# Causal masks added by VectorE while it takes the maximum, and GpSimd splitting q and k of the later attentions

### Which function is being tuned?

```python
x = layernorm(x + attention0(x))        # causal, 16 heads of 8
x = layernorm(x + experts0(x))          # 8 experts, top 2, relu
x = layernorm(x + attention1(x))        # causal, q and k by low-rank products, 16 heads of 8
x = layernorm(x + experts1(attention2(x)))  # attention2 not causal, heads of 4; experts with exact gelu, x0.3
# attention: softmax(scale * q @ k.T, masked above the diagonal if causal) @ v
```

### What does the change do?

The two diagonal chunks of a causal head had four 128 x 128 products each, and a product that put the mask in the bank ahead of them. The change takes the mask product away and lays the 36 blocks out anew: still 9 chunks of 512 columns, now 12 products instead of 18 and the two masks. A piece that ends at the diagonal (8 in a head) has its mask, which holds zeros and a triangle of large negative values, added by VectorE in the instruction that also takes the maximum, and the sum goes back to the bank; the other four pieces are reduced as before. The maxima of a tile are two instead of three. For the 16 items of q and k of the second and third attention, ScalarE copies the product with its bias to fp32 in SBUF and the shared bank is free; GpSimd then does two casts and two subtractions. VectorE's rest and ScalarE's second part drop out there. The first attention's q and k are split as before.

```diff
         self.causal = causal
         if causal:
-            diagonal = [[(i, i, 1) for i in range(4 * c, 4 * c + 4)] for c in range(2)]
-            self.by_query = diagonal + [
-                [(7, 0, 4)], [(7, 4, 3), (1, 0, 1)], [(6, 0, 4)], [(6, 4, 2), (2, 0, 2)],
-                [(5, 0, 4)], [(5, 4, 1), (3, 0, 3)], [(4, 0, 4)]]
-            self.maxima = 3
+            self.by_query = [
+                [(3, 0, 4)], [(7, 0, 4)], [(7, 4, 4)], [(6, 0, 4)], [(6, 4, 3), (0, 0, 1)],
+                [(5, 0, 4)], [(5, 4, 2), (1, 0, 2)], [(4, 0, 4)], [(4, 4, 1), (2, 0, 3)]]
             self.by_key = [
                 [(i, i, 1, 3) for i in range(4)], [(0, 4, 4, 0)], [(1, 4, 4, 1)], [(2, 4, 4, 2)],
...
             self.adds = 3
         else:
             self.by_query = [[(i, 4 * c, 4)] for i in range(TB) for c in range(2)]
-            self.maxima = 2
             self.by_key = [[(j, 4 * half, 4, 2 * half + j % 2)] for two in range(0, TB, 2) for half in range(2)
                            for j in range(two, two + 2)]
             self.masked = ()
...
             self.adds = 1
         self.chunks = len(self.by_key)
-    def query_diagonal(self, c):
-        return self.causal and c < 2
+    def ends_at_diagonal(self, t, first, count):
+        return self.causal and first + count - 1 == t
 ATTENTIONS = [Attention(0, 8, 8, True), Attention(1, 8, 8, True), Attention(2, 4, 4, False)]
...
     def at(n):
         return later(place, offsets[n])
     put(at(0), ("qk", i))
-    put(at(1), ("qk", i + 1), ("second", i))
-    put(at(2), ("v", L, c), ("second", i + 1))
-    put(at(3), ("third", i), ("third", i + 1))
+    put(at(1), ("qk", i + 1), ("split", i))
+    put(at(2), ("v", L, c), ("split", i + 1))
     return at(3)
...
             nc.gpsimd.affine_select(out=ident[:], in_=ident[:], compare_op=ALU.not_equal, fill=1.0, base=0,
                                     pattern=[[-1, P]], channel_multiplier=1).then_inc(sem("identity"), 1)
             constant(nc.gpsimd.memset(ident16[:], 0.0))
-            constant(nc.gpsimd.memset(mask16[:], 0.0))
+            constant(nc.gpsimd.memset(future[:], 0.0))
             pool.wait_ge(sem("constants"), made[0])
             constant(nc.gpsimd.affine_select(out=ident16[:], in_=ident16[:], compare_op=ALU.not_equal, fill=1.0, base=0,
                                              pattern=[[-1, P]], channel_multiplier=1))
-            constant(nc.gpsimd.affine_select(out=mask16[:], in_=mask16[:], compare_op=ALU.is_ge, fill=LOWEST, base=0,
-                                             pattern=[[0, 4], [-1, P]], channel_multiplier=1))
+            constant(nc.gpsimd.affine_select(out=future[:, 3 * P:4 * P], in_=future[:, 3 * P:4 * P], compare_op=ALU.is_ge,
+                                             fill=LOWEST, base=0, pattern=[[-1, P]], channel_multiplier=1))
             constant(nc.gpsimd.memset(tile_max[:], LOWEST))
             constant(nc.gpsimd.memset(minus_half[:], -0.5))
             constant(nc.gpsimd.memset(qk[:, :, 0, :], 0.0))
...
                         nc.gpsimd.tensor_tensor(x_plus[:, tiles(c), :], x[:, tiles(c), :],
                                                 w_sb[f"bo{L}"][:].unsqueeze(1).to_broadcast([P, TPC, D]), ALU.add
                                                 ).then_inc(sem("biased"), 1)
-                    if kind == "third":
+                    if kind == "split":
                         L, c, w = item_of(which[0])
-                        third(which[0], L, w, tokens(c)).then_inc(sem("part3"), 1)
+                        split(which[0], L, w, tokens(c))
                     if kind == "root":
                         k, chunks = which
                         group = slice(TPC * chunks[0], TPC * (chunks[-1] + 1))
...
                                                 ).then_inc(sem("rstd"), 1)
                     if kind == "route_gate":
                         route_gate(*which)
+            def split(i, L, w, t):
+                wd = ATTENTIONS[L].width
+                taken(pool, "qk", i)
+                whole, (part1, part2, part3) = rest[0:wd, i % 4, :], (parts[w][0:wd, p, t] for p in range(PARTS))
+                link(nc.gpsimd.tensor_copy(part1, whole))
+                link(nc.gpsimd.tensor_tensor(whole, whole, part1, ALU.subtract))
+                link(nc.gpsimd.tensor_copy(part2, whole))
+                nc.gpsimd.tensor_tensor(part3, whole, part2, ALU.subtract).then_inc(sem("part3"), 1)
             def route_gate(f, b):
                 s = of_sequence(b)
...
             def second(i, L, w, t):
                 wd = ATTENTIONS[L].width
-                if L == 0:
-                    act.wait_ge(sem("rest"), i + 1)
-                else:
-                    taken(act, "qk", i)
+                act.wait_ge(sem("rest"), i + 1)
                 nc.scalar.activation(parts[w][0:wd, 1, t], rest[0:wd, i % 4, :], ACT.Copy).then_inc(sem("part2"), 1)
             def bias_of(L, w):
...
                         wd = ATTENTIONS[L].width
                         loaded(act, f"attn{L}")
                         full(act, step)
-                        nc.scalar.activation(parts[w][0:wd, 0, tokens(c)], SHARED[0:wd, :], ACT.Identity,
-                                             **bias_of(L, w)).then_inc(sem("part1"), 1)
-                    if kind == "second":
-                        L, c, w = item_of(which[0])
-                        second(which[0], L, w, tokens(c))
+                        ge(act, "part3", which[0] - 3 - 2 * NCH)
+                        nc.scalar.activation(rest[0:wd, which[0] % 4, :], SHARED[0:wd, :], ACT.Identity,
+                                             **bias_of(L, w)).then_inc(sem("taken"), 1)
                     if kind == "route_exp":
                         f, b = which
                         act.wait_ge(sem("route_in"), B * f + b + 1)
...
                 wd = ATTENTIONS[L].width
                 bias = qkv_weights(ATTENTIONS[L])[4 + w]
                 dve.wait_ge(sem("part1"), i + 1)
-                if L > 0:
-                    ge(dve, "part3", i - 3 - 2 * NCH)
-                elif i >= 4:
+                if i >= 4:
                     dve.wait_ge(sem(("third_q", "third_k")[w]), i % 2 + 1)
                 if bias is None:
                     return nc.vector.tensor_tensor(rest[0:wd, i % 4, :], ps[0:wd, :], parts[w][0:wd, 0, t], ALU.subtract)
...
                 dve.wait_ge(sem("scores_q"), i + 1)
                 if c == 0:
                     ge(dve, "neg_max", g - RING + 1)
-                if a.query_diagonal(c):
-                    ins = nc.vector.tensor_reduce(tile_max[:, hd.slot, 4 * c:4 * c + 4, 0],
-                                                  s1[:].rearrange("p (t k) -> p t k", k=P), AX.X, ALU.max)
-                else:
-                    at = 0
-                    for t, first, count in a.by_query[c]:
-                        which = (1 if a.causal else 0) + first // 4
-                        ins = nc.vector.tensor_reduce(tile_max[:, hd.slot, t, which:which + 1],
-                                                      s1[:, at:at + P * count], AX.X, ALU.max)
-                        at += P * count
+                at = 0
+                for t, first, count in a.by_query[c]:
+                    largest = tile_max[:, hd.slot, t, first // 4:first // 4 + 1]
+                    if a.ends_at_diagonal(t, first, count):
+                        ins = nc.vector.tensor_tensor_reduce(
+                            out=s1[:, at:at + P * count], in0=s1[:, at:at + P * count], in1=future[:, P * (4 - count):4 * P],
+                            scale=1.0, scalar=LOWEST, op0=ALU.add, op1=ALU.max, accum_out=largest)
+                    else:
+                        ins = nc.vector.tensor_reduce(largest, s1[:, at:at + P * count], AX.X, ALU.max)
+                    at += P * count
                 ins.then_inc(sem("max_taken"), 1)
                 if c == a.chunks - 1:
                     dve.wait_ge(sem("max_taken"), CHUNKS[g + 1])
                     ge(dve, "neg_parts", 4 * (g - RING + 1))
-                    nc.vector.tensor_reduce(neg_max[:, hd.slot, :], tile_max[:, hd.slot, :, 0:a.maxima], AX.X, ALU.max,
+                    nc.vector.tensor_reduce(neg_max[:, hd.slot, :], tile_max[:, hd.slot], AX.X, ALU.max,
                                             negate=True).then_inc(sem("neg_max"), 1)
             def normalise(i):
...
                         before = at_place_before(run, g, k)
                         if c == batch[2] and before is not None:
                             between(before)
-                        if c == batch[3] and before is not None:
-                            rests(before)
                     if k == 0 and g - 2 >= run.start and HEADS[g - 2].ends_group:
                         normalise(GROUP[g - 2])
                 return found
...
                         full(dve, step)
```

(22 more changed lines are left out.)

### What did one profiled run look like?

One profiled execution on the slowest core, in us unless ns is written; L12 is line 12 of the kernel. 1 busy time (PEld: TensorE's weight loads), 2 busy tenths in 40 slices (PEclk: granted clock), 3 DMA queues, 4 the chain that ended last, 5 costly groups with the idle time before them and its releaser, 6 DMA issues. The chain is left out here.

```text
span 1185.9 us, 24900 instructions
## 1 busy us (share of the span) xinstructions
PE 1100.3 (93%) x8850; PEld 599.2 (51%) x8850; DVE 872.5 (74%) x2067; ACT 773.2 (65%) x1543; POOL 266.9 (23%) x795
## 2 busy tenths in 40 slices
PE   8999999999999999999988998888888898899997
PEld 6566666656766666666655532221122221137775
DVE  5988888772434497888867889899999989904335
ACT  4476766766444447676676667888888778874443
POOL 4234333232002023433334321011010011000001
PEclk9999999999999999999999999999999989999999
DMA  7245431110001601343221311002111000000000
GB/s 193 67 115 149 106 87 42 32 32 2 1 1 30 162 21 33 96 101 96 68 76 32 66 37 37 18 12 36 37 36 32 17 12 17 7 1 1 10 10 18
DMA packets 39563, 57.65 MB, mean 49 GB/s; under 512 B 9409, under 2 KB 14993, under 8 KB 39057
## 3 DMA queue, kind: packets, MB, share of 16 engines
q1 hardware_dynamic: 39440, 56.06, 19.3%
HBM read 30.81 MB, written 24.64 MB: 47 GB/s over the span
## 5 line engine op out<-in xcount | busy, mean ns | idle before, releaser
L908 ACT ACTIVATE probs<-bank 128x512 f32<-128x512 f32 x1088 | 577.0, 601 | 228.9 <-PE bank L1360 228.0
L1024 DVE TENSOR_REDUCE tile_max<-bank 128x1 f32<-128x512 f32 (+3 forms) x1152 | 614.1, 593 | 37.2 <-PE bank L1345 31.8
L1345 PE MATMUL bank<-qk 125*128 125x128 bf16 (+2 forms) x1664 | 385.2, 309 | 49.8 <-DVE tile_max L1024 44.3
L1360 PE MATMUL bank<-qk 128*128 128x128 bf16 (+1 forms) x1664 | 383.5, 308 | 5.8 <-ACT probs L908 5.3
L1389 PE MATMUL bank<-probs,v_head 128*32 128x512 f32 (+3 forms) x3328 | 304.6, 455 | 0.1
L1345 PEld LDWEIGHTS bank<-qk 125*128 125x128 bf16 (+1 forms) x1664 | 132.8, 97 | 310.8 <-DVE tile_max L1024 237.6
L1194 DVE SCALAR_TENSOR_TENSOR acc<-bank,gate,acc 128x128 f32<-128x128 f32 x248 | 69.7, 344 | 148.9 <-PE bank L1515 148.9
L1389 PEld LDWEIGHTS bank<-probs,v_head 128*32 128x32 f32 x3328 | 139.7, 109 | 53.3 <-issue 30.3
L1360 PEld LDWEIGHTS bank<-qk 128*128 128x128 bf16 (+1 forms) x1664 | 132.9, 96 | 57.3 <-ACT probs L908 21.8
L928 ACT ACTIVATE probs<-bank,sb_b 128x512 f32<-128x512 f32 x128 | 80.9, 683 | 120.7 <-PE bank L1503 120.7
L1515 PEld LDWEIGHTS bank<-sb_w,probs 128*128 128x128 f32 x1024 | 123.0, 192 | 23.1 <-issue 22.5
(11 more groups left out here) (145 smaller groups left out, 646.9 us busy)
## 6 DMA issues: line engine op xcount, KB each, us to landing
qk<-qk_parts SPq DMA_DIRECT2D x160, 144.0 KB
qk_parts<-q_parts SPq DMA_DIRECT2D x48, 192.0 KB, 2.4
qk_parts<-k_parts SPq DMA_DIRECT2D x48, 192.0 KB, 3.0
qk_parts<-q_parts SPq DMA_DIRECT2D x24, 96.0 KB, 2.3
qk_parts<-k_parts SPq DMA_DIRECT2D x24, 96.0 KB, 2.9
sb_w<-in_w SPq DMA_DIRECT2D x8, 256.0 KB, 3.7
sb_w<-in_w SPq DMA_DIRECT2D x2, 1024.0 KB, 5.8
qk<-neg_rows SPq DMA_DIRECT2D x96, 6.0 KB
```

Of the source, the lines that this page charges most:

```text
L908: nc.scalar.activation(probs[:, hd.probs_place(c), :], S2[i % len(S2)][:], ACT.Exp, scale=hd.a.scale).then_inc(sem("probs"), 1)
L1024: ins = nc.vector.tensor_reduce(tile_max[:, hd.slot, t, which:which + 1], s1[:, at:at + P * count], AX.X, ALU.max)
L1345: ins = mm(s1[:, at:at + P * count], qk[hd.query_rows, hd.place, 0, P * t:P * (t + 1)], qk[hd.query_rows, hd.place, 1, P * k0:P * (k0 + co ...
L1360: ins = mm(s2[:, at:at + P * count], qk[hd.key_rows, hd.place, 1, P * j:P * (j + 1)], qk[hd.key_rows, hd.place, 0, P * q0:P * (q0 + count) ...
```

### How long did it take before?

| what | value |
|---|---|
| time, median of three | 1185.36 us |
| profiled execution: its own time, its span | 1187.64 us, 1185.9 us |
| TensorE products (PE) busy | 1100.3 us, 93% |
| VectorE (DVE) busy | 872.5 us, 74% |
| ScalarE (ACT) busy | 773.2 us, 65% |
| GpSimd (POOL) busy | 266.9 us, 23% |
| mask products (L1340) in the span | 128, 49.7 us busy |
| mask products from 150 to 250 us | 24, so 12 causal heads |
| weight loads of the scores by query (L1345) waiting for VectorE's maxima, 150 to 250 us | 7.6 us |
| the same in the whole span | 237.6 us |
| GpSimd's third part of q, k (L655), one | 1146 to 1262 ns |

### What was predicted before the run?

TensorE was taken to bound the two causal attentions, with VectorE close behind. From 1185 us, 17 for the mask products and 3 for the splits gave 1165, put at 1166 us, range 1152 to 1198.

### Faster or slower?

The edit saved 1.6% of the run time.

The changed kernel takes 1166.49 us (median of four runs, 1165.68 to 1167.47) against 1184.53 us for the kernel before (four runs too): a ratio of 0.9843, 95% interval 0.9822 to 0.9863, so 18 us or 1.6% faster. The profiled execution of after took 1166.3 us, its span 1164.6 us.

A forecast was written before the change was run, and what follows sets the result against it.

The forecast's parts named there:

- TensorE bounds the causal stages and VectorE is second: Two causal attentions, 150 to 250 us: TensorE busy 95.6%, VectorE close behind at 81.6%, about 6.8 us a head.
- 128 slots of 0.23 us, 29 us, are the most that the mask part can give: Causal heads: two mask products removed from each of 64 heads, 0.46 us a head, 29 us at most.
- VectorE needs 7.3 us a head after the change, so no head is under 7.6 us: Causal heads: VectorE's dearer work takes 7.3 us, at 96% busy at least 7.6; TensorE would allow 7.8.
- each masked instruction costs VectorE 60 ns more: Eight additions with a maximum per causal head, each estimated 60 ns dearer, so 0.5 us a head.
- a bit over half of the slot time comes back, 17 of 29 us: Causal heads: waits between TensorE and VectorE grow, so 0.26 us a head is gained, 17 us.
- fewer, wider products give nothing more: Causal diagonal chunks: fewer products gain nothing, since four of 128 columns take one 0.23 us slot as well.
- the splits give 3 us: q and k items: VectorE loses 16 instructions of 0.7 us, the shared bank frees one step sooner; 3 us or so.
- GpSimd's masks and maxima have slack: Causal window: GpSimd, 34% busy, can take some 4.5 us for each q and k item.
- The way to end slower: Causal heads: new instruction 0.2 us above the reduction, VectorE needs 8.4 us, head 8.75, about 1209 us; slower 0.20.

The follow-up runs named there:

- the splits alone: Kernel before with only the 16 items of q and k split by GpSimd from an fp32 copy, mask products and layout as before: 1182.70 us.

### Why was the prediction right, and which of its steps were not?

**The main cause.** In most heads of the causal attentions TensorE is what the time hangs on, and the change takes two mask products from each of 64 causal heads. With the masks alone moved to VectorE, q and k as before, the kernel took 1170.38 us, 14.1 us less than the 1184.5 of before. With the splits alone it took 1182.70. The whole change gives 18 us: 1166.49 us against a forecast of 1166, in its range of 1152 to 1198.

**Step: TensorE bounds the causal stages and VectorE is second.** It held. The second issue of every mask product made the kernel 23.8 us slower, while 0.5 us a head less work for VectorE, in a kernel without mask products, made it only 4.9 us faster by the medians.

**Step: 128 slots of 0.23 us, 29 us, are the most that the mask part can give** (a slot is the time from the start of a product to the start of the next). As a bound it held, but it was far off even with VectorE's work untouched: with the products left out and nothing in their place the kernel took 1163.18 us, 21.3 us less. Two slots are 0.43 us and not 0.46, so 27.5 us over 64 heads. In the 61 heads that the timelines separate, 45 became shorter by these 0.43 us, 19.7 us together. The other 16 gave 2.0 us in place of 6.9, as TensorE waited there for VectorE's maxima, for ScalarE, or for parts of the maxima or of q and k.

**Step: VectorE needs 7.3 us a head after the change, so no head is under 7.6 us.** This missed. It was worked out from 100 us that hold slow heads (8.3 us each), in which VectorE also has other work. In the whole first causal attention VectorE was busy 6.3 us a head before (195.6 us over 31). After the change 35 of the 61 heads took under 7.6 us, the commonest 6.8 to 7.3, and 33 were under it before.

**Step: each masked instruction costs VectorE 60 ns more.** This was too much. The masked form takes 24 ns more on average (694 for 683 ns at 512 columns). Its read of the accumulator, 140 ns, starts together with the next instruction. From start to start a masked piece takes 8 ns more at 512 or 384 columns, and some 50 ns more at 256 or 128 columns where a plain reduction follows. The same layout with plain reductions took 1164.18 us, so the masked instructions cost 1170.38 - 1164.18 = 6.2 us by the medians. Over the two causal attentions in the profiles it is 8.7 us, without 1.6 us that the plain kernel spent at the lower of the two clock levels.

**Step: a bit over half of the slot time comes back, 17 of 29 us.** It was 14.1 us, and that it came so near is in part luck. The forecast took 12 us off in one lump, for waits between two engines that are both near their limit. The runs show 8 us off with VectorE's work as before, and 7 more (1163.18 to 1170.38) with the masks on VectorE. The total of 1166, half a microsecond off, is luck: the mask part gave 3 us less than forecast, the splits 1 us more, and the kernel before took 1 us less.

The Trainium skill's page "VectorE: DVE Perf Modes", section "Two Vector instructions with no wait between them", says that an operation which also writes out its accumulator is two instructions, the main one and an accumulator read. The trace agrees: 512 reads stand beside 512 custom operations.

**Step: fewer, wider products give nothing more.** It held. The new layout with plain reductions and the old one without mask products are 1 us apart.

**Step: the splits give 3 us.** The size held: 1.8 us alone by the medians and 3.9 on top of the masks. TensorE no longer waits for VectorE's rest to free the shared bank, and the heads of the third attention in which VectorE's rests fell are 2.7 us shorter over four heads. The step within it that GpSimd's masks and maxima have slack missed at one place: TensorE waited 3.2 us for the parts of a head's maxima that queued behind a split. That split takes 3.8 us from 456.48 to 460.25, not 4.5: its casts take 0.61 us and its subtractions 1.16. The Trainium skill's "GPSIMD Engine Reference", section "4.1 Engine selection", has one-input work roughly at line rate on GpSimd and two-input work about two times slower than on VectorE. The trace is near that for two inputs, with 1156 ns for a subtraction that takes VectorE 681, 1.7 times as long.

**The way to end slower** asked for 0.2 us more per masked instruction. Durations alone look close to that: 694 + 140 ns is 151 more than 683. The start times say 606 against 598 ns at 512 columns, and at most some 50 ns more for short pieces.

### What carries over to other kernels?

Count a removed slot of the bounding engine head by head and not by the average of a stage. Here 45 of 61 heads gave the two slots back whole and 16 gave little or nothing, since TensorE waited there for another engine; that is 0.72 of the slot time, and then the work moved to the neighbour cost 6 to 9 us more. Look at the granted clock of each stretch before two stages are compared: one head at a clock of 0.86 in place of 1.00 was 1.6 us longer and hid what the other heads had gained. Read the cost of an instruction from start to start of neighbours, not from durations, above all when it brings a second, short instruction. Before long work is put on an idle in-order engine, look at what small step behind it others wait for: a split of 3.8 us on GpSimd, 34% busy from 150 to 250 us before the change, held up TensorE for 3.2 us.

### What did the runs show of the hardware that was not expected?

The addition with a maximum, which reads two operands and writes the bank back, takes 694 ns at 512 columns, less than the 743 of the three-operand form and the same as a plain addition of two tensors (691). Its accumulator read of 140 ns starts together with the next instruction. At 512 columns the pair takes 8 ns more from start to start than a plain reduction; at 256 and 128 columns, with a plain reduction behind it, about 50 ns more (382 for 331 and 248 for 198).
